# Four graph layers on one core: norms folded into the neighbouring matrices, two more products split, three scalings on GpSimd

### What does this kernel compute?

```python
def LN(x): return (x - mean(x)) / sqrt(var(x) + 1e-5)

deg = sum(adj, -1)
x = LN(x + relu(concat([x, adj @ x / max(deg, 1e-6)]) @ W0.T))         # l0
H  = adj != 0                                                          # l1: two hypergraph convolutions
S  = H @ diag(1 / sum(H, axis=0)) @ H.T
dn = 1 / (H @ adj[0]) where positive
h  = LN(relu(dn * (S @ (x @ W1.T)) + b1)) * gamma + beta               # norm l1a, 512 wide
x  = LN(x + dn * (S @ (h @ W2.T)) + b2 + x)                            # norm l1b
x  = LN(x + adj @ (x @ Wl2 + bl2) / deg)                               # l2
Wh = x @ Wl3                                                           # l3: attention
e  = leaky_relu(Wh @ a1 + (Wh @ a2).T, 0.2)
att = softmax(where(adj > 0.5, e, -9e15), axis=1)
x  = LN(x + elu(att @ Wh))
```

### What was edited?

Norms l0, l1b and l2 are no longer applied to a 128x256 tile. Each norm's mean is taken out of the weights of the next product (W1, Wl2, Wl3 and the attention row lose their column means once, at the start), and its factor goes into the 128x128 matrix of the next aggregate. GpSimd makes these matrices for l0, l1a and l1b in a 128x128 multiply that waits for its own power; VectorE multiplies l2's factor into the attention matrix in the instruction that was there. The scores of l2 are taken from the unscaled tile and scaled afterwards on GpSimd (128x2), ScalarE makes the scaled `x3` for the residual. The products of layers 2 and 3 are split like the others, which adds a 128x256 subtraction each on VectorE. GpSimd's group operations are cut into one per graph, and the orders of all engines are rewritten. Cut to its core:

```diff
             def split_product(psum, hi, lo, w_hi, w_lo, ready):     # was there; 3 n matmuls
...
-            def product(psum, stationary, w, n, ready):
-                for c in range(n):
-                    mm = pe.matmul(psum[:, 0:F], chunk(stationary, c), w[:, c],
-                                   start=(c == 0), stop=(c == n - 1))
-                mm.then_inc(ready, 1)
-
             def conv1_aggregate(g):
-                made(pe, normed["l0"], g)
-                bank_free(g, z_split, ax_kept, -3)
-                made(pe, adj_kept, g)
-                aggregate(bank_agg, x1[:, g % 2], adj_sb[:, g % 8, 0:P], KT, sx_done)
+                made(pe, s_l0_ready, g)
+                bank_free(g, z_split, ax_split, -3)
+                aggregate(bank_agg, y0[:, g % 2], s_l0[:, g % 2], KT, sx_done)
...
             def l2_product(g):
-                made(pe, ax_kept, g)
-                bank_free(g, y_ready["l2"], ax3_kept, -2)
-                product(bank_l2, ax_t[:, g % 2], wl2, KT, l2_done)
+                made(pe, ax_split, g)
+                if g == 0:
+                    pe.wait_ge(wl_split, 2)
+                bank_free(g, y_ready["l2"], ax3_split, -2)
+                r = g % 2
+                split_product(bank_l2[:, 0:F], [chunk(ax_hi[:, r], c) for c in range(KT)],
+                              [chunk(ax_lo[:, r], c) for c in range(KT)], wl2_hi, wl2_lo, l2_done)
...
@@ ScalarE @@
+            def scale_x3(g):
+                act.activation(x3[:, r], y2[:, r], ACT.Copy, scale=rstd["l2"][:, r:r + 1])\
+                    .then_inc(x3_ready, 1)
...
@@ VectorE @@
-            def norm_apply(n, dst, mean, g):
-                dve.tensor_scalar(dst, Y[n][:, r], mean, rstd[n][:, r:r + 1],
-                                  ALU.subtract, ALU.mult).then_inc(normed[n], 1)
-            def scale_s(g):
-                made(dve, rstd_ready["l1a"], g)
-                freed(dve, sh_done, g)
-                dve.tensor_scalar(s_scaled[:, r], adj_sb[:, g % 8, 0:P], rstd["l1a"][:, r:r + 1], None,
-                                  ALU.mult).then_inc(normed["l1a"], 1)
+            def split_ax(g):
+                made(dve, ax_rounded, g)
+                freed(dve, l2_done, g)
+                dve.tensor_tensor(ax_lo[:, r], bank_agg[:, 0:KT * P], ax_hi[:, r].bitcast(F32),
+                                  ALU.subtract).then_inc(ax_split, 1)
+            def split_ax3(g):
+                made(dve, ax3_rounded, g)
+                freed(dve, l3_done, g)
+                dve.tensor_tensor(ax3_lo[:, r], bank_l2[:, 0:KT * P], ax3_hi[:, r].bitcast(F32),
+                                  ALU.subtract).then_inc(ax3_split, 1)
...
@@ GpSimd @@
+            def scaled(dst, matrix, n, g, ready):
+                pool.tensor_scalar(dst, matrix, rstd[n][:, g % 2:g % 2 + 1], None, ALU.mult)\
+                    .then_inc(ready, 1)
+            def scale_l0(g):
+                made(pool, rstd_ready["l0"], g)
+                made(pool, adj_kept, g)
+                freed(pool, sx_done, g)
+                scaled(s_l0[:, g % 2], adj_sb[:, g % 8, 0:P], "l0", g, s_l0_ready)
+            def scale_l1a(g):
+                made(pool, rstd_ready["l1a"], g)
+                freed(pool, sh_done, g)
+                scaled(s_l1a[:, g % 2], adj_sb[:, g % 8, 0:P], "l1a", g, s_l1a_ready)
+            def scale_l1b(g):
+                made(pool, rstd_ready["l1b"], g)
+                made(pool, an_ready, g)
+                freed(pool, ax_done, g)
+                scaled(an_l1b[:, g % 2], an_t[:, g // GROUP % 2, g % GROUP], "l1b", g, an_l1b_ready)
...
             def step(s):
-                stage(power, s, 2, "l0")
-                stage_group_begun(scale_group, s, 1)
-                stage_group_begun(scale_edges, s, -1)
-                stage_begun(split_xt, s, 0)
-                stage(power, s, 8, "l3")
-                stage(power, s, 3, "l1a")
-                stage(power, s, 4, "l1b")
-                stage(add_eps, s, 5, "l2")
-                stage(power, s, 5, "l2")
+                stage(scale_l0, s, 4)
+                stage(power, s, 5, "l1a")
+                stage(scale_l1a, s, 5)
+                stage(power, s, 6, "l1b")
+                stage(add_eps, s, 7, "l2")
+                stage(scale_l1b, s, 6)
+                stage(power, s, 7, "l2")
+                stage(scale_scores, s, 7)
+                stage_begun(scale_edges, s, 0)
+                stage_from_group1(scale_adjacency, s, 0)
+                stage_begun(split_xt, s, 1)
+                stage(power, s, 3, "l0")
+                stage(power, s, 9, "l3")
```

More of the change, by code:

```diff
@@ L53, in build @@
         wl3 = sb("wl3", [P, KT, F])
+        wl2_hi = sb("wl2_hi", [P, KT, F], F32R)
+        wl2_lo = sb("wl2_lo", [P, KT, F], F32R)
+        wl3_hi = sb("wl3_hi", [P, KT, F], F32R)
+        wl3_lo = sb("wl3_lo", [P, KT, F], F32R)
         wl3_t = sb("wl3_t", [P, KT, F])
@@ L62, in build @@
         wa_row = sb("wa_row", [P, 2, F])
+        wa_all = sb("wa_all", [P, 2, F])
+        wa_sum = sb("wa_sum", [P, 2])
+        wa_mean = sb("wa_mean", [P, 2])
         eps_col = sb("eps_col", [P, 1])
@@ L135, in build @@
         mean_var = {n: sb(f"mean_var_{n}", [P, 2, 2]) for n in DVE_NORMS}
-        mean_shift = {n: sb(f"mean_shift_{n}", [P, 2, 2]) for n in ACT_NORMS}
+        shift = {n: sb(f"shift_{n}", [P, 2]) for n in ACT_NORMS}
+        mean_l3 = sb("mean_l3", [P, 2])
+        EPS = {n: EPS_LN / 4 if n == "l1b" else EPS_LN for n in NORMS}
         var_eps = {n: sb(f"var_eps_{n}", [P, 2]) for n in NORMS}
@@ L166, in build @@
         rows_kept = sem("rows_kept")
+        wl_sums_made = sem("wl_sums_made")
+        wl_centred_ready = sem("wl_centred_ready")
+        wa_copied = sem("wa_copied")
+        wa_sums_made = sem("wa_sums_made")
+        wa_means_made = sem("wa_means_made")
         x_loaded = [sem(f"x_loaded{i}") for i in range(2)]
@@ L228, in build @@
         ax3_done = sem("ax3_done")
-        ax3_kept = sem("ax3_kept")
+        ax3_rounded = sem("ax3_rounded")
+        ax3_split = sem("ax3_split")
+        wl_rounded = sem("wl_rounded")
+        wl_split = sem("wl_split")
         l3_done = sem("l3_done")
@@ L239, in build @@
         shift_std_ready = sem("shift_std_ready")
-        normed = {n: sem(f"normed_{n}") for n in NORMS}
+        s_l0_ready = sem("s_l0_ready")
+        s_l1a_ready = sem("s_l1a_ready")
+        an_l1b_ready = sem("an_l1b_ready")
+        x3_ready = sem("x3_ready")
+        out_ready = sem("out_ready")
         y_ready["l1a"] = h_relu
         Y = {"l0": y0, "l1a": h, "l1b": y1, "l2": y2, "l3": y3}
-        LATE = 10
+        LATE = 9
         CONSTS = 4
@@ L277, in stage_begun, with stage_from_group1 @@
             if s - lag > 0:
+                stage(f, s, lag)
+        def stage_from_group1(f, s, lag):
+            if s - lag >= GROUP:
                 stage(f, s, lag)
@@ L378, in bank_free, with column_sums, w1_column_sums @@
                     pe.wait_ge(other, min(g + ahead + 1, GRAPHS))
+            def column_sums(psum, w, ready):
+                for c in range(KT):
+                    mm = pe.matmul(psum, ones_col[:].to_broadcast([P, P]), w[:, c],
+                                   start=(c == 0), stop=(c == KT - 1))
+                mm.then_inc(ready, 1)
+            def w1_column_sums():
+                pe.wait_ge(consts_set, CONSTS)
+                pe.wait_ge(w1_loaded, 16)
+                column_sums(bank_conv1[:], w1, w1_sums)
             def constant_rows():
+                pe.wait_ge(an_ready, GROUP)
                 pe.wait_ge(late_loads, 16 * LATE)
@@ L471, in conv2_aggregate @@
                     pe.wait_ge(rows_kept, 1)
-                aggregate(bank_sh, h[:, g % 2], s_scaled[:, g % 2], HT, sh_done)
+                aggregate(bank_sh, h[:, g % 2], s_l1a[:, g % 2], HT, sh_done)
             def conv2_product(g):
@@ L500, in l3_aggregate @@
                 made(pe, att_ready, g)
-                bank_free(g, ax3_kept, y_ready["l2"], 1)
-                aggregate(bank_l2, x3[:, g % 2], att_t[:, g % 2], KT, ax3_done)
+                bank_free(g, ax3_split, y_ready["l2"], 1)
+                aggregate(bank_l2, y2[:, g % 2], att_t[:, g % 2], KT, ax3_done)
             def l3_product(g):
-                made(pe, ax3_kept, g)
+                made(pe, ax3_split, g)
                 freed(pe, elu_x_ready, g, 1)
-                product(bank_l3, ax3_t[:, g % 2], wl3, KT, l3_done)
+                r = g % 2
+                split_product(bank_l3[:, 0:F], [chunk(ax3_hi[:, r], c) for c in range(KT)],
+                              [chunk(ax3_lo[:, r], c) for c in range(KT)], wl3_hi, wl3_lo, l3_done)
             def step(s):
-                stage(conv2_product, s, 5)
+                stage(conv1_aggregate, s, 3)
                 stage(adjacency, s, 0)
-                stage(l2_product, s, 6)
-                stage(conv1_aggregate, s, 3)
+                stage(l3_aggregate, s, 7)
+                if s == -11:
```

(173 more changed lines are left out.)

201 lines of the change are left out of this document (102 added, 99 removed).

### What did one profiled run look like?

One profiled execution on the slowest core, in us unless ns is written; L12 is line 12 of the kernel. 1 busy time (PEld: TensorE's weight loads), 2 busy tenths in 40 slices (PEclk: granted clock), 3 DMA queues, 4 the chain that ended last, 5 costly groups with the idle time before them and its releaser, 6 DMA issues. The chain is left out here.

```text
span 632.0 us, 15664 instructions
## 1 busy us (share of the span) xinstructions
PE 598.3 (95%) x3676; PEld 524.0 (83%) x3676; DVE 580.0 (92%) x2550; ACT 459.9 (73%) x1493; POOL 306.3 (48%) x483
## 2 busy tenths in 40 slices
PE   4879999999999999999999999999999999999983
PEld 2668898888889888888888888889888888889861
DVE  3579999999999999999999999999999999999993
ACT  3346777777777878777887777787778777877764
POOL 1225455545445555545555555555645545564321
PEclk9979999999999999999999999999999999999997
DMA  8311121212102211311312121131123122000000
GB/s 299 104 62 57 34 70 33 85 51 97 56 34 75 79 69 51 102 51 34 90 63 68 51 102 51 42 107 39 68 52 101 51 69 83 36 2 2 34 35 34
DMA packets 18090, 41.48 MB, mean 66 GB/s; under 512 B 4304, under 2 KB 4816, under 8 KB 18000
## 3 DMA queue, kind: packets, MB, share of 16 engines
q1 hardware_dynamic: 18000, 40.48, 20.0%
HBM read 32.05 MB, written 8.42 MB: 64 GB/s over the span
## 5 line engine op out<-in xcount | busy, mean ns | idle before, releaser
L1052 POOL TENSOR_TENSOR rstd_l<-var_eps_l,minus_half 128x1 f32<-128x1 f32 x192 | 134.5, 701 | 49.2 <-ACT squares_l L628 44.1
L448 PE MATMUL bank_l<-wl,ax_t 128*128 128x256 f32 x512 | 132.8, 382 | 1.8 <-ACT ax_t L617 1.4
L1052 POOL TENSOR_TENSOR rstd_l1a<-var_eps_l1a,minus_half 128x1 f32<-128x1 f32 x64 | 35.3, 552 | 159.4 <-ACT squares_l1a L628 159.4
L448 PEld LDWEIGHTS bank_l<-wl,ax_t 128*128 128x128 f32 x512 | 92.3, 191 | 14.3 <-ACT ax_t L617 2.0
L628 ACT ACTIVATE squares_l<-y,mean_shift_l 128x256 f32<-128x256 f32 x128 | 64.4, 504 | 44.9 <-DVE mean_shift_l L701 44.9
L442 PE MATMUL bank_sh<-s_scaled,h 128*128 128x128 f32 x512 | 68.8, 278 | 4.6 <-DVE w_centred L746 4.6
L442 PEld LDWEIGHTS bank_sh<-s_scaled,h 128*128 128x128 f32 x512 | 63.1, 194 | 5.7 <-issue 5.0
L628 ACT ACTIVATE squares_l1a<-h,mean_shift_l1a 128x512 f32<-128x512 f32 x64 | 46.3, 723 | 29.3 <-DVE mean_shift_l1a L701 29.3
L419 PE MATMUL bank_l<-w_hi,xt_hi 128*128 128x512 f32 x128 | 57.2, 447 | 7.6 <-DVE w_lo L719 7.0
L1077 POOL TENSOR_TENSOR xt_lo<-xt_in,xt_hi 128x256 fp32r<-128x256 f32 x64 | 48.0, 750 | 32.2 <-ACT xt_hi L561 32.2
L419 PE MATMUL bank_conv<-w_hi,sh_hi 128*128 128x256 f32 x256 | 63.0, 280 | 0.6 <-DVE sh_lo L866 0.6
(11 more groups left out here) (116 smaller groups left out, 1786.8 us busy)
## 6 DMA issues: line engine op xcount, KB each, us to landing
x_in<-in_x_nodes SPq DMA_DIRECT2D x16, 512.0 KB, 5.1
out_x<-out_st SPq DMA_DIRECT2D x16, 512.0 KB, 5.0
xt_in<-in_x_feats SPq DMA_DIRECT2D x15, 512.0 KB, 3.9
a_in<-in_adj_rows SPq DMA_DIRECT2D x16, 256.0 KB, 2.6
at_in<-in_adj_cols SPq DMA_DIRECT2D x16, 256.0 KB, 2.9
deg_row<-degrees_dram SPq DMA_DIRECT2D x15, 256.0 KB, 4.2
w_raw<-in_w_t SPq DMA_DIRECT2D x2, 512.0 KB, 6.3
w_raw<-in_w_t SPq DMA_DIRECT2D x2, 256.0 KB, 3.3
```

Source lines behind the costliest of these rows:

```text
L448: mm = pe.matmul(psum[:, 0:F], chunk(stationary, c), w[:, c], start=(c == 0), stop=(c == n - 1))
L1052: pool.tensor_tensor(rstd[n][:, r:r + 1], var_eps[n][:, r:r + 1], minus_half[:], ALU.pow).then_inc(rstd_ready[n], 1)
```

### What were the times without the change?

| what | value |
|---|---|
| median of three runs | 633.99 us |
| profiled execution | 633.81 us |
| its span in the trace | 632.0 us |
| TensorE matmul (PE) busy | 598.3 us, 95% of the span |
| TensorE weight load (PEld) busy | 524.0 us, 83% |
| VectorE (DVE) busy | 580.0 us, 92% |
| ScalarE (ACT) busy | 459.9 us, 73% |
| GpSimd (POOL) busy | 306.3 us, 48% |
| granted TensorE clock, mean | 0.987 of full speed |
| share of the chain that ended last | PE 18%, DVE 8%, issue 6%, POOL 1%, ACT 1% |

### Did it help?

Run time went down by 3.6%.

The changed kernel takes 611.25 us (median of 4 runs, 610.11 to 615.16) beside 634.45 us for the kernel before in the same comparison: a ratio of 0.9642, with a 95% interval of 0.959 to 0.9694. The profiled execution's span is 609.8 us; it was 632.0.

What follows compares the result with a forecast made beforehand. TensorE was taken to bound the steady part, VectorE close behind. From 634 us, 20 saved by the split products and 4 given back to waits and column sums made 618 us, 608 to 632 in 8 of 10 cases.

Steps and rivals of the forecast that it cites:

- what TensorE saves: Products of layers 2 and 3: split 0.71 us against plain 0.87, saving 0.16 each, 0.32 per graph, 20 us for 64 graphs.
- the step before: Old kernel, one conv2 product to the next: 8.95 us, with groups of matmuls following one another on TensorE without a gap.
- what is given back: Losses set against the 20 us saving: queue waits of 1 to 3 us and start work of 1 to 2 us; 4 in all.
- column sums at the start: Weights' column means taken out once at the kernel's start: 1 to 2 us added.
- Waits between queues: Engines' queues wait more often for one another: 0.02 to 0.05 us per step, 1 to 3 us in all.
- the other engines follow: Others keep up with 8.63 us steps: VectorE 8.3 or less, GpSimd under 8.3, ScalarE one pass on 6.9; none must bound.
- The rival: GpSimd's queue, scaling behind power and aggregates waiting, sets the step at 9.2 us: about 650 us; slower given 0.11.

### Why the time fell, and where the prediction was right

The change was forecast to bring 634 us down to 618, between 608 and 632. It took 611.25 us, faster by 3.6% and inside the range, with some 7 us more gained than forecast.

**The main cause has two parts, and the first pays only behind the second.** TensorE sets the step. The split products shorten its own work: with the two products put back to plain fp32 alone the changed kernel takes 623.62 us, 12.4 us more, in even steps of 8.93 us instead of 8.64. The folded norms and the new orders let TensorE work without resting: that same kernel, which has them and not the split, is 10.2 us faster than the kernel before, because the long steps of 9.3 us between those of 8.95 are gone. In those long steps TensorE had waited for VectorE: the weight load of layer 3's aggregate stood idle for 0.50 us, against 0.16 in the short ones, and started 0.11 us after VectorE's residual of layer 2 had left the PSUM bank that the two share. In the changed kernel this wait is gone. The split products without this relief don't pay: put alone into the kernel before they made it 677.03 us, 43 us slower, with VectorE busy 97.6% and TensorE waiting for it.

**Right in kind: what TensorE saves.** A plain product was read as 0.87 us and a split one worked out as 0.71 from the twelve matmuls of another split product: 0.32 us per graph for two, a step of 8.63 us. By the trace layer 2's split product takes 0.73 us and layer 3's 0.80, three steps in four take 8.64, and beside the same kernel with plain products, at 8.93, that is 0.29 us. The Trainium skill (FP8 and Floating Point Precision, section TensorE Precision Notes) gives true fp32 four passes through the array. The split product has three fp32r products in place of one fp32 product, and the trace agrees with that page in direction only, with 0.73 and 0.80 to 0.87 rather than three to four.

**Wrong in size: the step before.** The forecast took one step, 8.95 us, for all, and wrote that the matmuls follow without a gap. That step was a short one. The mean of the last 60 steps is 9.10 us before and 8.69 after, so a step gives 0.415 us and not 0.32, and 60 of them 24.9 us rather than the 20 for 64. A busy share of 99.3% on TensorE didn't show it: a long step of 9.34 us is counted as 9.22 us busy, since the ends of matmuls are modelled. The starts of the same matmul in successive steps did show it.

**So the size of the gain is partly luck.** The split products, the only gain in the sum, were put at 20 us before the waits and brought 12.4, with the longer fourth steps told below in it. The relief of the long steps, which the sum didn't have at all, brought 10.2.

**A little low: what is given back.** The column sums at the start were put at 1 to 2 us; the fourth graph's conv1 product starts 3.5 us later, and how much of that is the column sums and how much the new orders in the fill isn't shown. Waits between queues were put at 1 to 3 us: every fourth step is about 0.24 us longer, for the scores that GpSimd scales, some 3.6 us in 60 steps.

**Right: the other engines follow.** VectorE was put at 8.3 us per step or less; 94.62% of 8.69 us is 8.2. GpSimd was to stay under 8.3 us, and 83.22% of 8.69 is 7.2.

**The rival didn't come true.** The fear was that GpSimd's queue, with each scaling behind its power, would set the step at 9.2 us. A scaling takes it 0.62 to 0.67 us, over twice VectorE's 0.26 to 0.28, yet weight loads wait for GpSimd only 1.6 us in 300, and that for the scores. With the three scalings on VectorE instead the kernel took 623.95 us, 12.7 more: VectorE is then busy 98.3% and TensorE waits for its matrices. The Trainium skill (GPSIMD Engine Reference, section 4.1, Engine selection) sends elementwise work to VectorE and calls GpSimd roughly line rate for one input. The durations differ from the second statement here, and the kernel's time from the first: VectorE was the fuller engine, at 94.62% beside GpSimd's 83.22%.

**What stays open** is how the 10.2 us divide between fewer passes on VectorE and the new orders. Leaving one pass of 0.42 us out of the old kernel brought 3.8 us (629.97); moving the four node-degree operations to another place in its order cost 16.9 us (650.47). So the long steps aren't only a matter of VectorE's load; its order counts too. The old norms in the new orders weren't tried, nor the split products alone with VectorE's order worked over.

### What carries over to other kernels?

Read the step over several periods, at the starts of one and the same instruction: with group or pair work in the pipeline a single step can be the short one. A saving on the bounding engine that adds work to one that is nearly as full can be worth nothing, or less, until that engine is relieved; here the same split was worth +43 us before the relief and -12.4 us behind it. Work that nothing waits for can go to the engine with room, even where, as here, that engine takes twice as long for it.

### What did the runs show of the hardware?

- On GpSimd a multiply by a per-partition factor doesn't grow with its size in proportion: in the changed kernel it takes 615 to 668 ns for 128x128 and 464 ns for 128x2. The time of the small one isn't fixed either: 304 ns in the kernel with plain products, 603 ns in the one with the scalings on VectorE; why is not shown. Cut from one 128x512 operation with two tensors (1127 ns) into four 128x128 ones with a factor (615 ns each), the scaling of the edges went from 18.0 to 39.3 us in all.
- In these rows the first fp32r matmul behind fp32 ones holds TensorE longer than the next. Before the change the first two matmuls of a conv1 product start 308.64 and 308.96 us into the span, 0.32 apart, and the second and third 0.23. After it, the product of layer 3, which stands behind a plain aggregate, starts its first two 0.21 us apart (306.55 and 306.76), while that of layer 2, behind another split product, starts them 0.12 apart (302.08 and 302.20). So split products that stand next to one another pay it once, and layer 3's, which stands alone, takes 0.80 us where layer 2's takes 0.73.
